# ScalarE instead of VectorE copies the input projection into the padded images, and the tiles are projected in the order 1, 2, 0

### What is the reference?

```python
def layer_norm(x, w, b): ...
def ss2d(x, in_proj_w, conv_w, conv_b, ...):
    xz = x @ in_proj_w.T                       # 96 -> 2 * 192
    xc, z = jnp.split(xz, 2, axis=-1)
    xc = xc.transpose(0, 3, 1, 2)
    xc = conv(xc, conv_w, 'SAME', feature_group_count=192)   # 3x3, one filter a channel
    xc = silu(xc + conv_b)
    # xs: xc in row order, in column order, and both reversed
    # scan over 3136 positions: h = h*exp(dt*A) + dt*x*B ; y = sum(h*C), 16 states
    ...
x = x + ss2d(layer_norm(x, ln1_w, ln1_b), ...)
x = x + mlp(layer_norm(x, ln2_w, ln2_b))
t = t + attention(ln(t)); t = t + quantised_mlp(ln(t))
```

### Which lines change?

ScalarE makes the 24 copies of a pass in place of VectorE, in a loop that stands ahead of its SiLU loop. TensorE projects tiles 1, 2 and 0 in this order and convolves tile 0 afterwards as before. VectorE waits for each of its tiles by itself, instead of for all three, before it convolves it. A new counter tells ScalarE that the borders are zeroed.

```diff
+PROJECTED = (1, 2, 0)
...
+                act.wait_ge(bordered, p * TILES + TILES)
+                for at, t in enumerate(PROJECTED):
+                    with act.Fori(0, NRCH // 2) as q:
+                        for i in range(2):
+                            act.wait_ge(inproj_ready, (p * TILES + at) * NRCH + q * 2 + i + 1)
+                            apart(act)
+                            act.activation(xpad[t][:, ds(q * 14 + i * 7 + 1, 7), 1:1 + W],
+                                           ps[:, 2 + i, 0:RCH].rearrange("p (h w) -> p h w", w=W),
+                                           ACT.Copy).then_inc(padded, 1)
+
                 with act.Fori(0, NRCH // 2) as q:
                     for i in range(2):
                         act.wait_ge(conv_ready, p * NRCH + q * 2 + (i + 1))
...
-                    dve.memset(v[:, :, 0:WP:W + 1], 0.0)
+                    dve.memset(v[:, :, 0:WP:W + 1], 0.0).then_inc(bordered, 1)
...
-                for t in range(TILES):
-                    with dve.Fori(0, NRCH // 2) as q:
-                        for i in range(2):
-                            dve.wait_ge(inproj_ready, (p * TILES + t) * NRCH + q * 2 + i + 1)
-                            apart(dve)
-                            dve.tensor_copy(xpad[t][:, ds(q * 14 + i * 7 + 1, 7), 1:1 + W],
-                                            ps[:, 2 + i, 0:RCH].rearrange("p (h w) -> p h w", w=W)).then_inc(padded, 1)
-
-                dve.wait_ge(padded, (p * TILES + TILES) * NRCH + 2)
-                apart(dve)
                 for t in range(1, TILES):
+                    dve.wait_ge(padded, (p * TILES + PROJECTED.index(t) + 1) * NRCH + 2)
+                    apart(dve)
                     conv = xconv[:, t, :].rearrange("p (h w) -> p h w", w=W)
...
-                for t in range(TILES):
-                    in_proj(t)
+                for at, t in enumerate(PROJECTED):
+                    in_proj(at, t)
...
-                        pe.wait_ge(padded, (p * TILES + 1) * NRCH + 2)
+                        pe.wait_ge(padded, (p * TILES + PROJECTED.index(0) + 1) * NRCH + 2)
```

More of the change, by code:

```diff
@@ L205, in build @@
         padded = sem("padded")
+        bordered = sem("bordered")
         diag_ready = sem("diag_ready")
@@ L1130, in _, with in_proj @@
                 apart(pe)
-                def in_proj(t):
+                def in_proj(at, t):
                     with pe.Fori(0, NRCH // 2) as q:
                         for i in range(2):
-                            pe.wait_ge(padded, (p * TILES + t) * NRCH + q * 2 + (i + 1))
+                            pe.wait_ge(padded, (p * TILES + at) * NRCH + q * 2 + (i + 1))
                             col = q * 2 * RCH + i * RCH
```

### What does the profiler show before the change?

One profiled execution on the slowest core, in us unless ns is written; L12 is line 12 of the kernel. 1 busy time (PEld: TensorE's weight loads), 2 busy tenths in 40 slices (PEclk: granted clock), 3 DMA queues, 4 the chain that ended last, 5 costly groups with the idle time before them and its releaser, 6 DMA issues.

```text
span 11237.5 us, 132464 instructions
## 1 busy us (share of the span) xinstructions
PE 8103.7 (72%) x25660; PEld 4277.1 (38%) x25660; DVE 9079.6 (81%) x7926; ACT 4890.9 (44%) x8334; POOL 8584.2 (76%) x4788
## 2 busy tenths in 40 slices
PE   5777777766677777776667777777666777777766
PEld 2333333344333333334433333333443333333344
DVE  6899999954689999995478999999547899998954
ACT  2444444442344444444234444444423444444442
POOL 3999999931399999993149999999313999999921
PEclk9899989986789989898678998899867899899986
DMA  3666666630266656653026655665302666666620
GB/s 93 181 185 184 186 188 186 184 82 5 81 184 185 183 178 189 187 182 78 6 86 182 187 181 174 190 186 182 79 5 84 184 187 183 187 189 181 185 59 9
DMA packets 701605, 1637.38 MB, mean 146 GB/s; under 512 B 188807, under 2 KB 204488, under 8 KB 700308
## 3 DMA queue, kind: packets, MB, share of 16 engines
q1 hardware_dynamic: 654068, 1594.44, 47.2%
q10 hardware_dynamic: 47104, 38.55, 1.2%
HBM read 1590.90 MB, written 41.75 MB: 145 GB/s over the span
## 4 chain that ended last, share of the span: by engine, by line
POOL 30%; issue 26%; PE 21%; DVE 13%; DMA 5%; SPq 2%; ACT 1%; POOLq 1%; DVEq 1%; ACTq 0%
POOL arena L491 14%; POOL arena L500 7%; PE ps L1195 6%; DMA arena<-bc_scratch 4%; DVE arena L887 4%; PE ps L1291 4%; DVE arena L898 3%; PE ps L1168 3%; POOL arena L484 2%; POOL arena L481 2%; SPq L390 2%; DVE xconv L872 2%; PE ps L1320 2%; POOL arena L479 2%; POOL arena L471 2%
## 5 line engine op out<-in xcount | busy, mean ns | idle before, releaser
L887 DVE TENSOR_TENSOR_SCAN arena<-ps,carry,arena 128x784 f32<-128x784 f32 x3072 | 5604.3, 1840 | 303.8 <-POOL arena L491 264.2
L491 POOL TENSOR_TENSOR arena<-arena 128x784 f32<-128x784 f32 x3072 | 5635.4, 1864 | 115.3 <-DMA arena<-bc_scratch 113.1
L1195 PE MATMUL ps<-arena,ident 128*128 128x392 f32 x12288 | 4997.0, 544 | 0.0
L637 ACT ACTIVATE ps<-arena,negA 128x784 f32<-128x784 f32 x3072 | 2814.3, 916 | 4154.1 <-DVE arena L887 3927.8
L1195 PEld LDWEIGHTS ps<-arena,ident 128*128 128x128 f32 x12288 | 2565.0, 213 | 1540.6 <-issue 511.2
L1187 PE MATMUL ps<-arena,sel 96*128 (+1 forms) x4608 | 1280.1, 363 | 2008.1 <-DVE arena L898 1729.3
L898 DVE TENSOR_TENSOR arena<-arena,ps 128x784 f32<-128x784 f32 x2304 | 2184.3, 948 | 389.2 <-PE ps L1187 388.3
L457 POOL TENSOR_TENSOR arena<-arena,neg_half 112x4 f32<-112x4 f32 (+1 forms) x176 | 204.9, 1180 | 1890.1 <-DVE arena L1001 1705.8
L1187 PEld LDWEIGHTS ps<-arena,sel 96*128 96x128 bf16 x4608 | 357.8, 101 | 3256.9 <-DVE arena L898 2554.2
L500 POOL TENSOR_TENSOR arena<-arena 128x784 f32<-128x784 f32 x768 | 1430.4, 1862 | 106.9 <-PE ps L1195 105.5
L479 POOL TENSOR_TENSOR arena<-arena 128x784 f32<-128x784 f32 x192 | 357.2, 1861 | 519.4 <-ACT arena L593 519.4
(11 more groups left out here) (141 smaller groups left out, 6262.4 us busy)
## 6 DMA issues: line engine op xcount, KB each, us to landing
arena<-bc_scratch SPq DMA_DIRECT2D x2560, 392.0 KB
arena<-bc_scratch SPq DMA_DIRECT2D x2560, 196.0 KB
bc_scratch<-arena ACTq DMA_DIRECT2D x64, 196.0 KB, 3.7
xconv<-in_x SPq DMA_DIRECT2D x8, 1176.0 KB, 13.3
xn_scratch<-arena SPq DMA_DIRECT2D x4, 2352.0 KB, 10.6
c_scratch<-arena ACTq DMA_DIRECT2D x64, 147.0 KB, 3.9
arena<-c_scratch ACTq DMA_DIRECT2D x64, 147.0 KB, 3.1
arena<-xn_scratch SPq DMA_DIRECT2D x4, 2352.0 KB, 13.4
```

The source lines that it names most:

```text
L491: pool.tensor_tensor(hb[:, (t * N + i) % HSLOTS, :], u[:, t, :], b_sb[:, j, :], ALU.mult).then_inc(dbx_ready, 1)
L637: act.activation(dA[i % 2], dt[:, t, :], ACT.Exp, scale=negA[:, k * UPS + t * N + i:k * UPS + t * N + i + 1]).then_inc(dA_ready, 1)
L887: dve.tensor_tensor_scan(here, dA[i % 2], here, carry[:, t * N + i:t * N + i + 1], ALU.mult, ALU.add).then_inc(h_ready, 1)
L1195: mm = pe.matmul(ps[:, y_bank + h, 0:RCH], ident[:], buf[:, h * RCH:(h + 1) * RCH], start=False, stop=False, skip_group_check=True)
```

### How fast was the old version?

| what | value |
|---|---|
| time, median of 3 runs | 11213.32 us |
| time of the profiled execution | 11239.32 us |
| its span in the profile | 11237.5 us |
| TensorE matmul busy | 8103.7 us (72%) |
| VectorE busy | 9079.6 us (81%) |
| ScalarE busy | 4890.9 us (44%) |
| GpSimd busy | 8584.2 us (76%) |
| VectorE's share of the chain that ended last, `xconv` L872 | 2% |

### What was expected?

VectorE was taken to end phase 0, run four times, with TensorE ending it after the change; 40.3 us less about 4 us is 36 us, plus perhaps a little from less TensorE idling: 11175 us, between 11158 and 11194 us.

### Did it help?

| | before | after |
|---|---|---|
| median of 6 runs | 11215.71 us | 11139.52 us |
| lowest and highest | 11207.93 to 11226.77 us | 11131.5 to 11154.74 us |
| profiled execution, its span | 11239.32 us, 11237.5 us | 11154.74 us, 11152.9 us |

A forecast was written before the change was run, and what follows sets the result against it.

The forecast's parts named there:

- VectorE's end is replaced by TensorE's, and ScalarE's wait of 40.3 us goes: Phase 0: VectorE ends near 160 us, TensorE's convolution near 170 us; ScalarE's 10.07 us wait per pass goes.
- TensorE's projection is the same work and takes the same time: Phase 0: projection stays the same work, with TensorE's convolution of tile 0 still taking 47.58 us behind it.
- a ScalarE copy takes 588 ns: Projection copies: ScalarE's 128x392 pass out of PSUM takes 588 ns against VectorE's 568 ns, hardly more.
- ScalarE's hand-over in the last tile costs about 1 us a pass: Tile 0, projected last with two matmuls per chunk: ScalarE's hand-over limits the later pace, costing 1 us per pass.
- TensorE, idling less before the scans, may give back a little: Before the scans: TensorE idles less, which may give back a little time; no size given.
- a later rise of the clock would bring the time to 11225 us: TensorE's quicker pace delayed 25 us into the convolution: about 13 us lost per pass, 52 against 40 gained.
- the order of the tiles matters for VectorE's early start: Phase 0: VectorE starts once tile 1 alone is projected, about 100 us, and its two convolutions end near 160 us.

### Why the forecast had the direction right and the gain too small

The prediction forecast 11175 us, 38 us less; the measured time is 11139.5 us, 76 us less. The main cause is that the change gives two gains of which the prediction saw one. From the start of the projection to the last SiLU the four passes together became 69.8 us shorter: 40.4 us because ScalarE no longer waits for VectorE's convolution of tile 2, and 29.4 us ahead of TensorE's convolution, because TensorE's clock rises from 1.2 to 2.4 GHz 4 to 6 us after the projection starts instead of 25 to 28 us.

**That VectorE's end is replaced by TensorE's, and ScalarE's wait of 40.3 us goes: right.** The trace after has no such wait, and VectorE ends near 70 us after the start of the projection, well ahead of the 82 us at which the phase ends. With VectorE made to wait for all three tiles again, and all else as changed, the wait came back with 35.2 us and the stretch was 35.5 us longer.

**That TensorE's projection is the same work and takes the same time: wrong, and this is the step that failed.** The work is the same, but the time from its start to TensorE's convolution fell from 34.0 to 35.4 us to 27.6 to 27.8 us a pass. The prediction had seen that early matmuls took 0.68 us and later ones 0.33 us, and took the moment of the switch as given, or as something that the change could only put off. The switch is a rise of the granted clock from 0.50 to 1.00. Before the change VectorE's copy of 567 ns came back just too late: in every second chunk of two matmuls TensorE lost 46 to 66 ns, and through two tiles of such chunks, over 21 us, the clock stayed low although TensorE counts as busy all the time; it rose only in the third tile, whose chunks have four matmuls. With ScalarE's copy this gap is gone, and the clock rises within the first tile. Later, at the high clock, the change has gaps of up to 380 ns between such matmuls, and the clock stays up all the same: here the small gaps went with a clock that did not rise, and the larger ones did not bring it down.

Three runs bear this out. With ScalarE's copy made 588 ns long, as an Identity with a bias column, and nothing else changed, a gap of 26 to 48 ns came back, the clock rose 15 to 16 us after the start, again in the tile of four-matmul chunks, and the stretch became 17.6 us longer. With VectorE's copies and the old order, but four PSUM banks, four chunks outstanding and loops unrolled by four, there was no gap, the clock rose at 4 to 7 us, and the kernel was 40 us faster than before. With the change and the old order the clock rose at 4 us. So it is the gap behind the copy, not the engine and not the order. How small a gap would be harmless was not tried, and why larger ones at the high clock did no such harm stays open. The Trainium skill, in "TensorE: Matmul & The Clock Gate", section "A second HAM failure mode: psum-queue depth-cycling", tells of a matmul stream that idles for very short times while it cycles through PSUM banks and has its clock go up and down for it. The trace agrees that such short idle times and a low clock go together; but here the clock did not go up and down, it stayed at 0.50 until the gaps of 46 to 66 ns had ended, and at 1.00 it stayed through gaps of up to 380 ns.

**That a ScalarE copy takes 588 ns: mis-sized.** It takes 498 ns. The 588 ns were those of a SiLU with a bias column (one value for each partition), while the copy has none; made an Identity with a bias column of zeros, the same copy took 588 ns. The Trainium skill, in "ScalarE: Activation LUTs", section "What ACT_TABLE_LOAD costs", gives 186 ns and 0.833 ns per element for an ACTIVATE with immediate scale and bias, an estimate of 513 ns for 392 elements, and some 93 ns more for a bias column. The trace agrees with the second (588 less 498 is 90 ns) and comes within 15 ns of the first. These 90 ns decide on which side of the gap the kernel lies: with the copy at 588 ns the stretch was 52 us shorter than before the change, and not 70 us.

**That ScalarE's hand-over in the last tile costs about 1 us a pass: right in kind, too small.** At the high clock the chunks of tile 0 take about 0.89 us each, by 6.27 us for the last seven, where two matmuls alone take 0.66 us, and TensorE then waits 0.89 us for the last copy. From its first matmul of tile 0 to its convolution are 8.2 us, where sixteen matmuls at 0.329 us are 5.3 us: 2.9 us a pass, some 12 us in all and not 4 us. The 29.4 us are what is left with this cost taken off; with four banks outstanding and VectorE copying, the convolution started 23.2 to 24.6 us after the projection instead of 27.6 us.

**That TensorE, idling less before the scans, may give back a little: not shown.** The prediction's sum, 40.3 us less 4 us, is 36 us, and this term made it 38 us. From the last SiLU to the output norm the four passes took 13.6 us less after the change, but single passes of one execution differ by some 20 us there.

**That a later rise of the clock would bring the time to 11225 us: did not happen,** but it named the right quantity. The prediction had asked about it with one sign only; the same mechanism with the other sign was most of the missing gain.

**That the order of the tiles matters for VectorE's early start: not borne out.** With the old order and the rest of the change the kernel had 0.9920 of the time before, against 0.9925 with the new order. Tile 1 is then ready some 7 us later, and VectorE ends 2.4 us after TensorE's convolution, but still some 1 us before ScalarE has done the SiLU of tile 1 and turns to tile 2. So the order is not needed here, by a margin of about 1 us.

### What carries over to other kernels?

Where a matmul loop hands its PSUM banks (the memory that TensorE writes) to another engine, look at the spacing of its matmuls and at the granted clock, not at the busy share: here 50 ns lost in every second chunk went with some 20 us more at half the clock, while the busy share read 100%; larger gaps after the rise did not bring the clock down. When a change alters the length of the copy or the number of banks in such a loop, cost both the wait that it takes away and the moment at which the clock rises, with either sign. And take the cost of a copy from a row of the same form: here ScalarE's pass with a bias column took 90 ns more than the copy without.

### What did the runs show that was not expected?

- Gaps of 46 to 66 ns, one in every second chunk of 1.31 us, went with a granted clock of 0.50 for as long as they lasted, over 21 us, in all four passes; without them the clock was at 1.00 after 4 to 7 us, in all passes of the change and of the three other kernels that had no such gap at the low clock.
- At the high clock gaps of up to 380 ns between matmuls, in tiles with two matmuls a chunk, left it at 1.00: with the tiles in the old order and the rest of the change they went on for 10 to 11 us of each pass.
- ScalarE copied 128x392 out of PSUM in 498 ns, VectorE in 567 ns; a ScalarE pass of 588 ns left smaller gaps between the matmuls (26 to 48 ns) than VectorE's 567 ns (46 to 66 ns).
- With two banks more in loops unrolled by four, and VectorE copying as before, the kernel gained 40 us without the change; the two have not been tried together.
